# Decoder layer (gated linear attention, decayed memory, experts) in fp32 on one core: moves, splits and evictions reordered at the edges of the batch loop

## What was changed

Nothing is added or taken away but one wait; the rest is a new order. On SyncE, in step 15, `move(b, 3)` is issued after the first load of w2 instead of before it. On ScalarE, in step 1, the squares of the context come after the last `y_high` instead of the third, and `grow_memory` after the gate of the next batch instead of before it; in step 16 the high part of the first w2 comes before the table load of Gelu. On GpSimd the wait for `u_done` before `x_low` goes, and in step 1 `context_low` comes after both rotations instead of between them. On VectorE, in step 1, the scan of head 3 comes before the last `y_low`, and `sum_gates` before the last four scans instead of after them.

```diff
--- before.py
+++ after.py
@@ -509,11 +509,11 @@
                     move(b, 0)
                     move(b, 2)
                     move(b, 1)
-                if b.within(B):
-                    move(b, 3)
                 if b.n == B - 1:
                     sp.wait_ge(decay_done, b.after(NH, NH))
                     load_w2(Step(0), 0)
+                if b.within(B):
+                    move(b, 3)
                 if (b + 1).within(B):
                     following(b + 1)
 
@@ -713,9 +713,10 @@
                         y_high(b - 1, c)
                     if b.n == 1 and c == 0:
                         square_x(b + 1)
-                    if b.n == 1 and c == 2:
+                    if b.n == 1 and c == KC - 1:
                         square_ctx(b - 1)
                     if b.n == B and c == 0:
+                        split_w2(Step(0), 0)
                         act.activation(warm[:], one[:], ACT.Gelu)
                     if (b - 2).within(B) and b.n <= B and c == (2 if b.n == B else 0):
                         scale_x2(b - 2)
@@ -723,8 +724,6 @@
                         expert_normalize(Step(0), 0)
                     if b.n == B and c in (1, 3):
                         gelu(Step(0), c // 2)
-                    if b.n == B and c == 1:
-                        split_w2(Step(0), 0)
                 if b.n == -1:
                     weights_high(2)
                     square_x(b + 1)
@@ -734,8 +733,6 @@
                     gate_low(b + 1)
                 if b.n == -1:
                     x_high(b + 2)
-                if b.n == 1:
-                    grow_memory(b - 1)
                 if (b + 1).within(B):
                     gate(b + 1)
                 if b.n == B - 1:
@@ -743,7 +740,7 @@
                     act.wait_ge(e_const_in, 16 * 3)
                     for k in range(KC):
                         token_high(Step(0), k)
-                if (b - 1).within(B) and b.n != 1:
+                if (b - 1).within(B):
                     grow_memory(b - 1)
                 if b.n == B - 1:
                     square_ctx(b)
@@ -927,7 +924,6 @@
                 if (b + 1).within(B):
                     rms_scale(b + 1)
                     if b.n >= 2:
-                        pool.wait_ge(u_done, (b - 2).after(NT, NT))
                         x_low(b + 1)
                 if b.n == B:
                     pool.wait_ge(u_done, (b - 2).after(NT, NT))
@@ -952,9 +948,9 @@
                     expert_scale(Step(0), 0)
                 if b.within(B):
                     rotate(b, 2)
-                    if b.n == 1:
-                        context_low(b - 1)
                     rotate(b, 3)
+                if b.n == 1:
+                    context_low(b - 1)
                 if b.n == 0:
                     pool.wait_ge(decay_done, 2)
                     residual(b)
@@ -1220,11 +1216,11 @@
                 scans(b, 2)
                 y_low(b - 1, 2)
                 rope_parts(b, 2)
+                scans(b, 3)
                 y_low(b - 1, 3)
-                scans(b, 3)
                 rope_parts(b, 3)
+                sum_gates(b + 1)
                 scans(b, 4, 5, 6, 7)
-                sum_gates(b + 1)
                 add_residual(b - 1, 0)
                 add_residual(b - 1, 1)
                 norm_stats(b - 1, 0)
```

## What the kernel has to compute

```python
# x, ctx_1024: (16, 256, 512) float32
# stage 1: h = rmsnorm(x) * norm_w; q, k, v = heads(h); q, k = rope(q), rope(k)
#          f, g, o = sigmoid gates of h, per head and token
def step(M, inp):
    M = M * f_t[..., None, None] + g_t[..., None, None] * scale * (k_t[..., :, None] * v_t[..., None, :])
    y_t = jnp.einsum('bhd,bhde->bhe', q_t, M) * o_t[..., None]
    return (M, y_t)
# x = layernorm(x + y @ Wout.T + bout)
# stage 2: r_t = 0.9 * r_{t-1} + ctx_t * ctx_t;  x = layernorm(x + x * r)
# stage 3: xn = layernorm(x) * gamma + beta, 8 experts, each with its own eighth of the 1024 tokens of a micro batch
h = jax.nn.gelu(jnp.einsum('metd,edf->metf', xe, w1) + b1[None, :, None, :], approximate=False)
y = jnp.einsum('metf,efd->metd', h, w2) + b2[None, :, None, :]
# x = layernorm(x + (x + y))
```

## Baseline

| | |
|---|---|
| time, median of 3 runs | 1261.89 us (1260.48 to 1264.48) |
| profiled execution, time / span | 1261.89 us / 1260.1 us |
| PE (TensorE) busy | 1240.9 us, 98% |
| DVE (VectorE) busy | 782.8 us, 62% |
| ACT (ScalarE) busy | 460.9 us, 37% |
| POOL (GpSimd) busy | 737.7 us, 59% |
| granted clock of TensorE | full in all 40 slices |
| w_raw<-in_w, 1024 KB, issue to landing | 7.8 us, median of 64 |
| qkT<-rot, 64 KB, issue to landing | 2.0 us, median of 256 |

### One profiled run, no edit

How to read it: one execution, slowest core, us unless ns; L and a number is a source line. 1 busy time by engine, 2 the same in 40 slices (tenths; PEclk the granted TensorE clock), 3 DMA queues, 4 the chain that set the end, 5 groups by cost and what they waited for, 6 DMA issues and landing times.

```text
span 1260.1 us, 19325 instructions
## 1 busy us (share of the span) xinstructions
PE 1240.9 (98%) x6682; PEld 1010.0 (80%) x6682; DVE 782.8 (62%) x1297; ACT 460.9 (37%) x629; POOL 737.7 (59%) x519
## 2 busy tenths in 40 slices
PE   8999999999999999999999999999999999999998
PEld 7777888888888888778888888888888888888886
DVE  5898888888888888953544544634734535445424
ACT  5223333333333322544434443534435344343420
POOL 4876665656566665667457275284385384472651
PEclk9999999999999999999999999999999999999999
DMA  7778887877876786536316235245073073162310
GB/s 274 157 152 161 162 160 154 159 160 160 161 160 155 160 156 123 144 141 242 100 60 225 91 108 197 71 169 180 28 248 126 0 275 100 51 232 94 118 51 33
DMA packets 178107, 179.52 MB, mean 142 GB/s; under 512 B 44732, under 2 KB 121484, under 8 KB 178060
## 3 DMA queue, kind: packets, MB, share of 16 engines
q1 hardware_dynamic: 177548, 178.64, 53.0%
q10 hardware_dynamic: 512, 0.26, 0.1%
HBM read 137.55 MB, written 17.18 MB: 123 GB/s over the span
## 4 chain that ended last, share of the span: by engine, by line
PE 60%; DVE 1%; issue 0%; POOL 0%; ACT 0%; POOLq 0%; DVEq 0%; ACTq 0%
PE qk_ps L87 5%; PE qk_ps L89 5%; PE qk_ps L88 5%; PE v_ps L87 5%; PE v_ps L89 5%; PE v_ps L88 5%; PE gate_ps L87 5%; PE gate_ps L89 5%; PE gate_ps L88 5%; PE s_ps L87 3%; PE s_ps L89 3%; PE s_ps L88 3%; PE y_ps L87 3%; PE y_ps L89 2%; PE y_ps L88 2%
## 5 line engine op out<-in xcount | busy, mean ns | idle before, releaser
L1006 POOL TENSOR_TENSOR w_lo<-w_raw,w_hi 128x2048 fp32r<-128x2048 f32 x31 | 143.4, 4626 | 101.3 <-ACT w_hi L760 101.3
L1342 DVE CAST hid_hi<-gate_ps 128x512 fp32r<-128x512 f32 x62 | 42.8, 690 | 196.8 <-ACT gate_ps L800 184.5
L998 POOL TENSOR_TENSOR w_lo<-w_raw,w_hi 128x2048 fp32r<-128x2048 f32 x32 | 148.0, 4626 | 13.6 <-ACT w_hi L770 13.6
L1088 DVE TENSOR_TENSOR_SCAN decays<-f_all,diag 128x384 f32<-128x384 f32 x128 | 151.0, 1218 | 0.6
L87 PE MATMUL qk_ps<-xT_parts,wqkv_hi 128*128 128x256 f32 x512 | 148.3, 290 | 1.7 <-ACT c_both L688 0.8
L89 PE MATMUL qk_ps<-xT_parts,wqkv_lo 128*128 128x256 f32 x512 | 144.4, 282 | 0.0
L88 PE MATMUL qk_ps<-xT_parts,wqkv_hi 128*128 128x256 f32 x512 | 144.2, 282 | 0.0
L1342 DVE CAST hid_hi<-v_ps 128x512 fp32r<-128x512 f32 x62 | 42.8, 690 | 148.2 <-ACT v_ps L800 148.2
L800 ACT ACTIVATE v_ps<-v_ps,b_cols 128x512 f32<-128x512 f32 x64 | 42.4, 662 | 198.9 <-PE v_ps L89 198.9
L87 PEld LDWEIGHTS qk_ps<-xT_parts,wqkv_hi 128*128 128x128 f32 x512 | 96.4, 188 | 12.7 <-issue 7.9
L800 ACT ACTIVATE gate_ps<-gate_ps,b_cols 128x512 f32<-128x512 f32 x64 | 42.2, 659 | 175.9 <-PE gate_ps L89 175.6
(11 more groups left out here) (238 smaller groups left out, 3221.0 us busy)
## 6 DMA issues: line engine op xcount, KB each, us to landing
w_raw<-in_w SPq DMA_DIRECT2D x64, 1024.0 KB, 7.8
f_all<-f_dram SPq DMA_DIRECT2D x16, 1024.0 KB, 5.0
qkT<-rot SPq DMA_DIRECT2D x256, 64.0 KB, 2.0
xT_raw<-in_xT SPq DMA_DIRECT2D x16, 512.0 KB, 12.9
x_both<-in_x SPq DMA_DIRECT2D x16, 512.0 KB, 11.6
f_all<-f_dram SPq DMA_DIRECT2D x16, 512.0 KB, 6.1
c_both<-in_ctx_in SPq DMA_DIRECT2D x16, 512.0 KB, 13.5
x_both<-x_dram SPq DMA_DIRECT2D x8, 1024.0 KB, 5.0
```

The source lines that it names most:

```text
L998: pool.tensor_tensor(w2_lo[s % 2][:], w2_raw[s % 2][:], w2_hi[s % 2][:].bitcast(F32), ALU.subtract)\
L1006: pool.tensor_tensor(w1_lo[s % 2][:], w1_raw[s % 2][:], w1_hi[s % 2][:].bitcast(F32), ALU.subtract)\
L1088: dve.tensor_tensor_scan(decays[:, n, :], f_all[:, n, :], diag[:], 0.0, ALU.mult, ALU.add).then_inc(decay_done, 1)
L1342: dve.tensor_copy(high, up_ps[c % 2][:]).then_inc(hid_hi_done, 1)
```

## Measured

The kernel now needs 1.2% more time.

The changed kernel takes 1277.11 us (median of 4; 1275.42 to 1280.56) against 1262.37 us of the kernel before beside it. The ratio is 1.0116, 95% interval 1.0102 to 1.013: 14.6 us slower (12.9 to 16.4). The profiled execution has a span of 1274.7 us against 1260.1 us.

What follows compares the result with a forecast made beforehand. The prediction took TensorE, busy 98% of the span, to bound the kernel. It summed 1261.9 + 3.2 (step 1) + 3.6 (last batch) = 1268.7 us and predicted 1268.5 us, range 1264.5 to 1273.

Steps and rivals of the forecast that it cites:

- TensorE sets the time, and only its waits count: Whole kernel: TensorE is busy 98% of the span, so only a change that makes or removes its waits moves the end.
- The dropped GpSimd wait released nothing that TensorE waited for: GpSimd's wait for u_done ahead of x_low: dropping it frees nothing TensorE waits for; no term in the sum.
- upward risk of 2 to 4 us: A late row of rms at the earlier gate sum, or the earlier x_low slowing VectorE in the loop, adds 2 to 4 us.
- The last batch, +3.6 us: Fourth rotated part moves behind the 1 MB w2 load, lands near 539.8; third scores, at 536.24 before, come 3.6 us later.
- Step 1, +3.2 us: At 60 to 75 us: eviction behind the gate frees the bank at about 72.8; scores at 74.5 instead of 71.36, +3.2 us.
- nothing on TensorE gets shorter by more than some tenths: Whole kernel: the change shortens nothing on TensorE by more than some tenths of a us, so no gain enters the sum.
- The earlier split of w2 hides under this: Last batch, ScalarE: the earlier split waits for the same w2 load as the late fourth move, so it adds nothing.

## Review

### Why the prediction was wrong

The forecast had the direction and two of the places right and was too low by more than half: +6.6 us forecast, +14.6 us measured (12.9 to 16.4). The main cause of the outcome is two pieces of the change. The move of the fourth rotated part of q and k behind the first 1 MB load of w2 alone makes the kernel 7.0 us slower (4.9 to 9.1). The GpSimd wait that was dropped ahead of the low part of x alone makes it 5.3 us slower (3.4 to 7.1). With both undone and the rest of the change left in, 4.8 us are left (3.0 to 6.7). By the two traces the 14.6 us arise as 0.9 up to the first scores of step 3, 5.5 in the loop to step 14, 0.7 on the way to the last batch, and 7.5 in the last batch.

**TensorE sets the time, and only its waits count.** Right. It is busy 98% of the span before and after, and each part of the loss shows as a TensorE wait, or as matmuls at a lower clock behind one.

**"The dropped GpSimd wait released nothing that TensorE waited for."** This step failed, and it is the largest miss. It looked for what the wait held up, not for what it kept apart. The wait on `u_done` let GpSimd start the low part of x (2.4 us, reading and writing SBUF) only when VectorE had done its pair of products of the residual with the memory, whose two tensors both lie in SBUF. Without it the two meet: in the colliding steps the pair takes 3.54 us instead of 1.40 and ends 0.55 us after GpSimd does, so the second product made next to no headway beside it. VectorE is behind by about 1 us when the next rotated parts are due, and TensorE waits 0.8 us for them in about every second step, and 0.2 to 0.3 us for the masked scores. With the wait dropped alone, the loop from the third to the fourteenth step took 414.03 us instead of 407.75: 6.3 us. The prediction named the low part of x slowing VectorE only as part of an upward risk of 2 to 4 us, and put nothing of it into the sum. That a VectorE instruction with two SBUF inputs contends with a GpSimd instruction that reads SBUF, for ports that only one of the two holds at a time, is what the Trainium skill states on the page "SBUF — State Buffer", section "Who interferes with whom". The trace agrees: the second product, 0.74 us by itself, shows 2.9 us beside GpSimd's 2.38 us.

**The last batch, +3.6 us.** The mechanism was right and the size was half. TensorE waited for the fourth part of qkT as forecast, but 5.0 us with the move late alone (5.2 in the changed kernel). The estimate let the move land 0.6 us behind w2's data. In the changed kernel TensorE started 1.8 us behind ScalarE's use of that data (548.64 against 546.81), 1.2 us more than that, and the data itself came into use 6.0 us after its load was issued, against 5.4 before. So from the first to the third scores of this batch TensorE took 11.3 us against 5.97 before, 5.3 more and not 3.6. The transfers landed 7.4 us after the first was issued, against a median of 2.0 us. SyncE's 2.43 us for issuing the four was over at 543.70, 3.1 us before ScalarE used w2, so the issuing does not explain the delay. The second part of the term was not in the estimate at all: after the idle time TensorE ran from 548 to 553 us at a granted clock of 0.50, 1.2 instead of 2.4 GHz. With the move late alone the slower matmuls cost 1.4 us; in the changed kernel the way from the third to the fourth scores took 5.44 us instead of 3.24, 2.2 us more. On the page "DMA: Bandwidth & Descriptors", section "Queues, rings and completion order", the Trainium skill says that each DMA engine takes the descriptors of one queue in their order. The trace agrees: the small moves did not overtake the load in front of them and landed 7.4 us after their issue.

**Step 1, +3.2 us.** The place was right, the size of the end effect was not. The memory bank came free about when the forecast said (72.6 us measured, 72.8 forecast), but by luck. The forecast let the scans keep their 6.62 us and slide by 0.8; in fact two things that it had left to its risks both came and cancelled. VectorE waited 2.31 us for the rms rows before the earlier gate sum, and its four scans took 3.48 us, with GpSimd idle beside them. The next scores were 4.2 us late instead of 3.2, since the two shares ran at a granted clock of 0.57. But one step later only 0.9 us of it was left. In the kernel before, TensorE waits in step 2 for masked scores (1.4 us), for rotated parts (0.8) and for an eviction (0.8). A TensorE that arrives later finds these ready; the changed kernel has none of the three. The order of step 1 alone made the kernel 0.9 us slower, with an interval from 0.4 faster to 2.1 slower. The sum carried the delay to the end as if nothing behind it had slack, and the forecast that nothing on TensorE gets shorter by more than some tenths failed here by these 3.0 us.

**"The earlier split of w2 hides under this."** Right, in the changed kernel. With the split put back there, the kernel was 15.4 us slower than the one before (13.2 to 17.5), no better than the 14.6 with it. By itself the same move of the split costs 4.6 us (2.8 to 6.4), since ScalarE stands until w2 has landed and the high part of y stands behind it; the traces show 2.8 us of it as waits in the last batch. That is also why the costs of the four parts, taken alone, do not add up: 5.3 + 7.0 + 0.9 = 13.2 us without the split is near the measured 14.6, while with it the sum would be 17.8.

What stays open: in the profile of the split alone the waits of the last batch explain about 2.8 of its 4.6 us. The rest may be scatter: that execution lost 2.0 us before step 3, where the split does nothing, but with one execution it is not shown. Why VectorE's pair is long in only about every second step of the loop can be read from the trace, though no run tests it. The second product starts 0.66 us after the pair. In the long steps GpSimd starts 0.5 to 0.6 us after the pair does and so comes first; in the others it starts 1.3 us after it and comes too late to hold the second product up.

### What to carry to other kernels

A wait can serve two engines that share no data: before a wait is dropped as needless, look at what would then run at the same time as the instruction behind it, above all a VectorE instruction with two SBUF inputs beside a GpSimd one. A small transfer behind a large load in one queue lands only behind the load (here 1.8 us after the load's data was in use), so order a queue by who waits first. A delay on the critical engine counts only as far as the waits behind it do not take it up: list them before adding it to the sum, and add the slower clock where a long idle time of TensorE stays (1.2 to 2.2 us here).

### What the runs showed that I had not expected

After its waits of 3.9 and 5.2 us TensorE came back at a lower clock: in the changed kernel the granted clock was 0.57 from 73 to 76 us and 0.50 from 548 to 553 us, and the same matmul of 256 columns showed 0.41 instead of 0.28 us. Each time the full clock was back a few microseconds later; the price was 1.2 us in step 1 and 1.4 to 2.2 us in the last batch, about 30 to 40% on top of the wait itself. After the 1.6 us wait that the early split alone makes in the last batch it stayed at 1.00, but waits of about 2.5 us were enough. With the dropped wait alone and with the late move alone, TensorE waited 2.5 and 2.6 us for moved parts at the first scores of step 2, where neither edit has changed anything yet, and the granted clock was 0.50 from 72 to 75 us. The second scores of these two kernels in that step came at 80.0 and 79.5 us instead of 76.7, and the first of step 3 at 107.4 and 107.2, against 107.2 before: this delay too was given back.

Four scans on VectorE took 3.48 us with GpSimd idle, and 6.62 us beside GpSimd's work on SBUF in the kernel before.
